# One-core graph layer, attention and routed experts: row scalings on ScalarE instead of GpSimd, and a reordered hand-over from the graph loop to attention

## The chip, the cores and the metric

The program runs on one core of one Trainium2 chip. The metric is the device time of one execution in microseconds; lower is better. The profile is of one execution; the other times are of executions without it.

## What is computed

The input x has 2048 rows of 256, adj is a symmetric 2048x2048 matrix of zeros and ones. A graph layer is applied to the normalised rows, then an attention block with eight heads over all 2048 rows, then a layer with eight experts of which each row takes two (capacity 410 rows each). All is float32.

```python
def gnn(x, adj):            # x: normalised rows
    gate_a = sigmoid(concat(adj @ x, x) @ Wa.T + ba)
    gate_b = sigmoid(concat(adj @ x, x) @ Wb.T + bb)
    h = x @ W_sa
    e = where(adj != 0, exp(-leaky_relu(s_left[:, None] + s_right[None, :], 0.01)), 0)
    x_a = (e / (e.sum(1, keepdims=True) + 1e-5)) @ h
    x_b = adj @ (x @ W_gcnb) + b_gcnb
    return sigmoid(gate_a * x_a + gate_b * x_b)

x = x + gnn(layernorm(x), adj)
z = layernorm(x)            # the block's residual input
x = x + block(z)            # block: z + attention(ln1(z)), then ln2 and the experts
```

The two layer norms in a row (of x and then ln1 of z) are folded: both are an affine map of the same row of x, with its mean and one of two factors.

## The kernel before

The program is written engine by engine, with each engine's instruction order laid out by hand and semaphores between the engines. 2048 rows are 16 tiles of 128. Before the loop, x is normalised and projected, and the adjacency rows are loaded by GpSimd (load_adj, L584) and turned by SyncE with a transposing DMA (turn_adj, L455) into adjT, four tiles (a chunk) at a time.

**Graph loop.** Four chunks c of four result tiles each; in each 16 groups jt (one per tile of source rows), 64 groups n in all. TensorE does 20 matmuls in a group (L807 to L825): two for each of four result tiles with G (the b branch, into banks B[4] to B[7]) and three with H (the a branch, with the weights e split into a high and a low half of float16, into B[0] to B[3]). The weights of a group come from ScalarE's exp_e(n) (L1189), VectorE's mask(n) (L1449), ScalarE's high_e(n) (L1197) and VectorE's low_e(n) (L1459). W has four buffers and E16 three, so high_e(n) and low_e(n) wait until TensorE is done with group n - 3. In iteration n ScalarE issues high_e(n + 1) and exp_e(n + 3) (L1207 to L1219), VectorE mask(n + 2) and low_e(n) (L1529 to L1550).

**After each chunk**, spread over the groups of the next: read_sums copies the banks out (ScalarE L1171, four copies of 128x257; VectorE L1466, four additions of 128x258), and TensorE's first group of the next chunk waits bank by bank for both. Then gate and tanh_gates make the gates, scale_gates scales them; GpSimd's gate_xb (L607) multiplies the four tiles of xb by their gate; VectorE's apply_gate (L1488), ScalarE's tanh_gnn and VectorE's make_x1 (L1495) give the new X; x1_stats and x1_var give mean and variance; GpSimd raises them to a power (inv_std2, L613), and makes Z (make_z, L621) and NB (make_nb, L628), the normalised rows with one and the other factor. NB lies where the adjacency rows of b < 4 were, so it waits for their last turning. GpSimd also splits the projection weights into halves (split_w, L636: three instructions 768 wide for each of two k), between chunk 1 and chunk 2.

**Hand-over.** After the last group: TensorE turns NB (turn_nb, L828), makes constant shifts (make_shifts), six of 16 projections of q and k (make_qk(m), QK_JOBS) and two of eight of v (make_v(i)), and make_vo, a constant row. ScalarE copies the turned rows' high half (high_h, L1222) and each projection (keep_qk, L1227, twice per projection; keep_v), VectorE the low half (low_h, L1522), GpSimd the low half of each projection (low_qk, L671), then adds a row to each tile of Z (bias_z). GpSimd is strictly in order: the rows of one chunk stand before the gate products of the next, and make_z(3) before low_qk(0).

**First maxima.** With the ring of 17 slots before attention (make_max, L911) the other ten projections and six make_v are interleaved, job j at slot SIDE_AT[j] (L384 to L389). SyncE then copies q and k into stacks in 60 small DMAs, 12 for each of five sets (L487 to L498), the first after low_qk(5). ScalarE's exponents (L1316) wait at indices 6, 10 and 14 for the last three sets, because their buffers lie over the sources.

Attention (16 units of 32 steps) and the experts are not touched.

## Time and profile before

| | us |
|---|---|
| runs: median of 3 (lowest to highest) | 948.87 (945.03 to 949.08) |
| profiled execution, time | 943.93 |
| its span | 942.1 |
| TensorE, VectorE, ScalarE, GpSimd busy | 837.2, 661.6, 541.4, 567.7 |
| mean granted clock of TensorE | 0.946 |

The span is from the first to the last instruction. PE is TensorE (PEld its weight loads), DVE VectorE, ACT ScalarE, POOL GpSimd, SP SyncE; a q behind an engine is its queue. PEclk is the granted clock as a share of 2.4 GHz. L and a number is a line of the kernel. In the timelines a row is: start, duration, engine, line, operation, output and inputs, count, and in brackets how long the engine idled before it and whom it waited for. Matmuls overlap each other, so a matmul's duration is longer than its distance to the next.

### The profile page before, as it was taken

The numbers are of one execution on the slowest core, as the hardware profiler recorded it, in microseconds if no ns is written. First come the engines' busy times: TensorE is split into PE (matmuls) and PEld (weight loads), VectorE is DVE, ScalarE is ACT, GpSimd is POOL, SyncE is SP. The second block draws the span as 40 slices with busy tenths as digits, with TensorE's granted clock in tenths as the row PEclk, the third lists the DMA queues.
The fourth block names the chain that finished last, engine by engine and source line by source line (L and its number), as shares of the span: only waits on it lengthen the run. The fifth ranks groups of instructions, "written<-read, shape, count | busy, mean of one in ns | idle before, by whom it ended". The sixth has DMA issues, their size and how long they took to land.

```text
span 942.1 us, 18526 instructions
## 1 busy us (share of the span) xinstructions
PE 837.2 (89%) x7366; PEld 477.1 (51%) x7366; DVE 661.6 (70%) x1082; ACT 541.4 (57%) x968; POOL 567.7 (60%) x360
## 2 busy tenths in 40 slices
PE   2979999797889999999999999999777548899994
PEld 1758888685344444444444444444444325455552
DVE  6856778666577888888888888887645646567561
ACT  2455656444656777677677767777323236476671
POOL 3330243948768999999999999999333455121122
PEclk9999999999988999999999999999879569899997
DMA  7999939000361000000020000000001255644410
GB/s 188 178 177 98 177 80 300 1 1 3 78 164 29 1 2 2 1 2 1 1 91 2 2 1 1 2 1 1 1 23 32 112 171 178 245 145 148 136 36 27
DMA packets 86059, 66.94 MB, mean 71 GB/s; under 512 B 50668, under 2 KB 78663, under 8 KB 85972
## 3 DMA queue, kind: packets, MB, share of 16 engines
q1 hardware_dynamic: 80724, 51.58, 21.6%
q0 software_dynamic: 5248, 14.16, 6.5%
q8 instruction: 59, 0.97, 0.4%
q14 instruction: 28, 0.23, 0.1%
HBM read 44.80 MB, written 16.39 MB: 65 GB/s over the span
## 4 chain that ended last, share of the span: by engine, by line
PE 73%; POOL 9%; DVE 7%; issue 5%; DMA 2%; ACT 2%; SPq 1%; POOLq 0%; DVEq 0%; ACTq 0%
PE B L941 14%; PE B L955 14%; PE wide L924 8%; PE B L1137 6%; PE wide L823 6%; PE wide L1123 5%; PE B L961 4%; PE B L820 4%; PE B L876 2%; PE wide L997 2%; POOL Z L625 2%; POOL R L633 2%; POOL moe_x L732 1%; PE B L778 1%; DMA T<-moe_in 1%
## 5 line engine op out<-in xcount | busy, mean ns | idle before, releaser
L1316 ACT ACTIVATE R<-B 128x512 f32<-128x512 f32 x512 | 275.2, 599 | 146.4 <-PE B L941 89.8
L1586 DVE TENSOR_REDUCE mx<-wide 128x2 f32<-128x1024 f32 x256 | 304.0, 1221 | 75.6 <-PE wide L924 74.2
L703 POOL TENSOR_TENSOR scratch<-scratch,R 128x1024 f32<-128x1024 f32 x135 | 318.5, 2359 | 17.6 <-ACT R L1316 8.2
L941 PE MATMUL B<-R 97*128 97x256 f16 x1024 | 160.6, 280 | 0.0
L955 PE MATMUL B<-R 128*32 128x256 f32 x2048 | 151.4, 395 | 0.0
L941 PEld LDWEIGHTS B<-R 97*128 97x128 f16 x1024 | 79.8, 99 | 101.2 <-ACT R L1316 49.1
L823 PE MATMUL wide<-R,scratch 128*128 128x257 f16 x768 | 128.1, 276 | 0.0
L820 PE MATMUL B<-R 128*128 128x258 f16 x512 | 99.5, 276 | 14.2 <-DVE scratch L1463 7.7
L739 POOL DMA_INDIRECT out_dram<-R x32 | 31.0, 968 | 115.3 <-DVE R L1727 107.6
L823 PEld LDWEIGHTS wide<-R,scratch 128*128 128x128 f16 x768 | 75.9, 99 | 10.5
L955 PEld LDWEIGHTS B<-R 128*32 128x32 f32 x2048 | 48.5, 110 | 60.0 <-ACT R L1316 32.0
L1455 DVE SCALAR_TENSOR_TENSOR scratch<-scratch,cap_j,R 128x512 f32<-128x512 f32 x64 | 50.9, 796 | 35.6 <-ACT scratch L1194 30.5
L1123 PE MATMUL wide<-T,R 128*128 128x410 f16 x384 | 74.6, 342 | 1.3 <-DVE T L1717 1.3
L1201 ACT ACTIVATE scratch<-scratch 128x512 f16<-128x512 f32 x64 | 40.5, 632 | 58.0 <-PE wide L823 46.2
L1137 PE MATMUL B<-R 128*128 128x410 f16 x384 | 70.1, 343 | 0.0
L1737 DVE TENSOR_TENSOR R<-R 128x410 f16<-128x410 f32 x64 | 37.5, 586 | 38.8 <-ACT R L1341 38.8
L1338 ACT ACTIVATE R<-wide,b1c 128x410 f32<-128x410 f32 x64 | 38.1, 595 | 42.1 <-PE wide L1123 39.9
L820 PEld LDWEIGHTS B<-R 128*128 128x128 f16 x512 | 50.0, 99 | 23.2 <-issue 8.6
L1137 PEld LDWEIGHTS B<-R 128*128 128x128 f16 x384 | 37.4, 99 | 30.0 <-issue 2.1
L1123 PEld LDWEIGHTS wide<-T,R 128*128 128x128 f16 x384 | 37.8, 99 | 28.3 <-issue 3.3
L611 POOL TENSOR_SCALAR R<-R,gt 128x256 f32<-128x256 f32 x16 | 17.4, 1103 | 53.6 <-DVE gt L1484 53.6
L961 PE MATMUL B<-R,onesf 128*32 128x256 f32 x664 | 49.5, 387 | 0.0
(175 smaller groups left out, 1117.9 us busy)
## 6 DMA issues: line engine op xcount, KB each, us to landing
R<-in_L_ffn_w_dram SPq DMA_DIRECT2D x16, 1024.0 KB, 7.3
R<-in_adj_dram POOLq DMA_DIRECT2D x16, 512.0 KB, 12.0
moe_x<-blank SPq DMA_DIRECT2D x1, 3212.5 KB
moe_in<-blank SPq DMA_DIRECT2D x1, 3200.0 KB
R<-moe_x SPq DMA_DIRECT2D x8, 385.5 KB
R<-scratch SPq DMA_DIRECT2D x24, 128.0 KB, 2.3
T<-moe_in SPq DMA_DIRECT2D x8, 384.0 KB
XI<-in_x_dram SPq DMA_DIRECT2D x4, 512.0 KB, 5.0
```

Source lines behind the costliest of these rows:

```text
L703: nc.gpsimd.tensor_tensor(p_sum[:, u % 2], PT[:, SUM_KT[0] % PTK, :] if i == 1 else p_sum[:, u % 2], PT[:, SUM_KT[i] % PTK, :], ALU.add).t ...
L820: mm(B[4 + i][:, 0:GW], adjT[:, c % 2, jt, i, :], G[:, q, jt, :], start=(jt == 0 and q == 0), stop=(jt == T - 1 and q == 1))
L823: ins = mm(B[i][:, 0:D + 1], E16[:, n % 3, r, rows_i], H[:, q, jt, 0:D + 1], start=(jt == 0 and k == 0), stop=(jt == T - 1 and k == 2))
L924: ins = mm(slot[:, j * BANK:(j + 1) * BANK], high_of(0, g)[hi, qs], high_of(1, g)[hi, ks], start=True, stop=True)
L941: ins = mm(B[SCORE_BANK[m % 3]][:, j * UQ:(j + 1) * UQ], k_stack[0:HROWS + 1, h, kt * P:(kt + 1) * P], q_stack[0:HROWS + 1, h, c * UQ:(c + ...
L955: ins = mm(B[6][h * DK:(h + 1) * DK, 0:UQ], V[:, kt, (4 * g + h) * DK:(4 * g + h + 1) * DK], PT[:, kt % PTK, h * UQ:(h + 1) * UQ], start=F ...
L961: ins = mm(B[6][h * DK:(h + 1) * DK, UQ:2 * UQ], onesf[:, :], src[:, h * UQ:(h + 1) * UQ], start=False, stop=last)
L1123: ins = mm(B[2 + m % 2][:, 0:CAP], w1_of[e % 2][:, a, k, f * P:(f + 1) * P], xeT[e % 2][:, b, k, :], start=(n == 0 and k == 0), stop=(n == ...
L1137: ins = mm(B[4 + d][:, 0:CAP], w2_of[e % 2][:, a, f, d * P:(d + 1) * P], hid[e % 2][:, b, f, :], start=(f == 0 and n == 0), stop=(f == FT ...
L1316: A(PT[:, kt % PTK, pair * 2 * UQ:(pair + 1) * 2 * UQ], B[SCORE_BANK[m % 3]], ACT.Exp, scale=SCALE).then_inc(p_made, 1)
L1455: v.scalar_tensor_tensor(out=W[:, n % 4, :], in0=W[:, n % 4, :], scalar=cap_j[:, jt:jt + 1], in1=adjT[:, c % 2, jt, :, :].rearrange("p i n ...
L1586: v.tensor_reduce(mx[:, :, :].rearrange("p (r j q) a -> p r q a j", r=2, j=2)[:, k // 8, k // 4 % 2, k % 4, :], slot_of(u, k)[:, :].rearra ...
```

## The change

1. gate_xb, make_z and make_nb move from GpSimd to ScalarE. gate_xb becomes a Copy with the gate as scale; the normalised rows become Identity with scale rstd and bias shift = -mean * rstd. VectorE makes minus_mean, GpSimd the product shift (two factors, four tiles) behind each power.
2. GpSimd's order is then: all adjacency loads, then inv_std2(c) for each chunk with split_w behind that of chunk 1, then low_qk. bias_z(t) waits for z_made on its own.
3. At a chunk's end ScalarE issues high_e and exp_e of the running iteration before read_sums, and VectorE reads an iteration later (jt 1 instead of 0). The steps that follow are one iteration later too. ScalarE's new steps stand at jt 4 (gate_xb), 10 (make_nb of the chunk before last) and 15 (make_z, and make_nb(2) at the end).
4. Behind the loop, TensorE's order is make_qk(2), turn_nb(2), make_qk(3), make_vo, make_v(1), turn_nb(3), make_qk(4), make_qk(5); make_vo writes B[6] instead of B[7] and waits for the copy of make_v(0). VectorE makes the first half of x1 before it reads the shifts. make_z(3) follows keep_qk(5) on ScalarE.
5. The side jobs begin at slot 1 instead of 0, and slot 15 has two.

```diff
...
         rstd = sb("rstd", [P, 2, T])
+        minus_mean = sb("minus_mean", [P, T])
+        shift = sb("shift", [P, 2, T])
         sc = sb("sc", [P, T, 2])
...
         x1_made = sem("x1_made")
+        shift_made = sem("shift_made")
         z_made = sem("z_made")
...
         SIDE_JOBS = [("qk", m) for m in range(EARLY, 16)] + [("v", i) for i in range(V_EARLY, T // 2)]
-        SIDE_AT = tuple(range(14)) + (15, 16)
+        SIDE_AT = tuple(range(1, 14)) + (15, 15, 16)
...
-            def gate_xb(c):
-
-                pool.wait_ge(gates_scaled, c + 1)
-                for i in range(QUAD):
-                    nc.gpsimd.tensor_scalar(xb[:, i, 0:D], xb[:, i, 0:D], gt[:, i, 7:8], None, ALU.mult).then_inc(xb_gated, 1)
-
             def inv_std2(c):
...
-            def make_z(c):
-
                 pool.wait_ge(rstd_made, n_var[0])
-                for t in range(c * QUAD, (c + 1) * QUAD):
-                    nc.gpsimd.tensor_scalar(Z[:, t, :], X[:, t, :], mv[:, t, 0:1], rstd[:, 0, t:t + 1],
-                                            ALU.subtract, ALU.mult).then_inc(z_made, 1)
-
-            def make_nb(c):
-
-                for b in range(QUAD):
-                    pool.wait_ge(adj_turned[b], 32)
-                for t in range(c * QUAD, (c + 1) * QUAD):
-                    nc.gpsimd.tensor_scalar(NB[:, t, :], X[:, t, :], mv[:, t, 0:1], rstd[:, 1, t:t + 1],
-                                            ALU.subtract, ALU.mult).then_inc(nb_made, 1)
+                nc.gpsimd.tensor_tensor(shift[:, :, ts], rstd[:, :, ts],
+                                        minus_mean[:, ts].unsqueeze(1).to_broadcast((P, 2, QUAD)), ALU.mult).then_inc(shift_made, 1)
...
                 load_adj(t)
+            for t in range(3 * QUAD, T):
+                load_adj(t)
             for c in range(CH):
-                gate_xb(c)
-                if c == 0:
-                    for t in range(3 * QUAD, T):
-                        load_adj(t)
                 inv_std2(c)
-                make_z(c)
                 if c == 1:
-                    make_nb(0)
                     for k in range(KT):
                         split_w(k)
-                if c == 2:
-                    make_nb(1)
-                    make_nb(2)
...
+                pool.wait_ge(z_made, t + 1)
                 nc.gpsimd.tensor_tensor(Z[:, t, :], Z[:, t, :], rows[:, 0, :], ALU.add).then_inc(z_biased, 1)
-            pool.wait_ge(z_made, T)
             for m in range(16):
...
                 pe.wait_ge(bv_spread, KT)
+                pe.wait_ge(v_kept, 1)
                 for k in range(KT):
-                    ins = mm(B[7][:, 0:D], bv_bc[:, k, :], wqkvo[:, 3, k, :], start=(k == 0), stop=(k == KT - 1))
+                    ins = mm(B[6][:, 0:D], bv_bc[:, k, :], wqkvo[:, 3, k, :], start=(k == 0), stop=(k == KT - 1))
                 ins.then_inc(vo_done, 1)
...
                 if i == 1:
+                    pe.wait_ge(shifts_kept, 1)
+                if i == 2:
                     pe.wait_ge(vo_kept, 1)
...
             make_v(0)
+            make_qk(2)
             turn_nb(2)
+            make_qk(3)
             make_vo()
-            make_qk(2)
             make_v(1)
-            for m in range(3, 5):
+            turn_nb(3)
+            for m in range(4, 6):
                 make_qk(m)
-            turn_nb(3)
-            make_qk(5)
...
+            def gate_xb(c):
+
+                act.wait_ge(gates_scaled, c + 1)
+                for i in range(QUAD):
+                    A(xb[:, i, 0:D], xb[:, i, 0:D], ACT.Copy, scale=gt[:, i, 7:8]).then_inc(xb_gated, 1)
+
+            def make_z(c):
+
+                act.wait_ge(shift_made, c + 1)
+                for t in range(c * QUAD, (c + 1) * QUAD):
+                    A(Z[:, t, :], X[:, t, :], ACT.Identity, bias=shift[:, 0, t:t + 1], scale=rstd[:, 0, t:t + 1]).then_inc(z_made, 1)
+
+            def make_nb(c):
+
+                for b in range(QUAD):
+                    act.wait_ge(adj_turned[b], 32)
+                act.wait_ge(shift_made, c + 1)
+                for t in range(c * QUAD, (c + 1) * QUAD):
+                    A(NB[:, t, :], X[:, t, :], ACT.Identity, bias=shift[:, 1, t:t + 1], scale=rstd[:, 1, t:t + 1]).then_inc(nb_made, 1)
+
             def tanh_gnn(c, h):
...
                 c, jt = divmod(n, T)
-                if c > 0 and jt == 0:
-                    read_sums(c - 1)
                 if 0 <= n + 1 < GROUPS:
...
                     exp_e(n + 3)
-                if c > 0 and jt == 1:
+                if c > 0 and jt == 0:
+                    read_sums(c - 1)
+                if c > 0 and jt == 2:
                     tanh_gates(c - 1)
+                if c > 0 and jt == 4:
+                    gate_xb(c - 1)
                 for h in range(2):
-                    if c > 0 and jt == 6 + h:
+                    if c > 0 and jt == 7 + h:
                         tanh_gnn(c - 1, h)
+                if c > 1 and jt == 10:
+                    make_nb(c - 2)
+                if c > 0 and jt == 15:
+                    make_z(c - 1)
+                    if c == CH - 1:
+                        make_nb(c - 1)
             act.wait_ge(bias_in, 160)
...
             high_h(0)
+            gate_xb(CH - 1)
             tanh_gnn(CH - 1, 0)
...
             keep_v(0)
+            keep_qk(2)
             high_h(2)
-            keep_qk(2)
+            keep_qk(3)
             keep_v(1)
-            for m in range(3, 5):
+            high_h(3)
+            for m in range(4, 6):
                 keep_qk(m)
-            high_h(3)
-            keep_qk(5)
+            make_z(CH - 1)
...
                 settle()
+                step(v.tensor_scalar(minus_mean[:, ts], mv[:, ts, 0], -1.0, None, ALU.mult))
                 step(v.tensor_scalar(veps[:, 1, ts], mv[:, ts, 1], 1.0 + EPS, EPS * EPS, ALU.mult, ALU.add))
...
                     continue
-                if jt == 0:
+                if jt == 1:
                     read_sums(c - 1)
                     gate(c - 1)
-                if jt == 2:
+                if jt == 3:
                     scale_gates(c - 1)
                 for h in range(2):
-                    if jt == 4 + h:
+                    if jt == 5 + h:
                         apply_gate(c - 1, h)
-                    if jt == 8 + h:
+                    if jt == 9 + h:
                         make_x1(c - 1, h)
-                    if jt == 9 + h:
+                    if jt == 10 + h:
                         x1_stats(c - 1, h)
-                if jt == 11:
+                if jt == 12:
                     x1_var(c - 1)
...
             apply_gate(CH - 1, 1)
+            make_x1(CH - 1, 0)
             dve.wait_ge(shifts_done, 1)
...
                             ALU.add).then_inc(shifts_kept, 1)
-            make_x1(CH - 1, 0)
             make_x1(CH - 1, 1)
...
             low_h(2)
+            low_h(3)
             dve.wait_ge(vo_done, 1)
-            v.tensor_tensor(rows[:, 0, :], B[7][:, 0:D], rows[:, 0, :], ALU.add).then_inc(vo_kept, 1)
-            low_h(3)
+            v.tensor_tensor(rows[:, 0, :], B[6][:, 0:D], rows[:, 0, :], ALU.add).then_inc(vo_kept, 1)
...
             def read_max(u, k):
```

## Rows read from the trace of the kernel before

**Rows 1.** The page: busy time by engine; the chain's shares by engine.
```profile
PE 837.2 (89%) x7366; PEld 477.1 (51%) x7366; DVE 661.6 (70%) x1082; ACT 541.4 (57%) x968; POOL 567.7 (60%) x360
...
PE 73%; POOL 9%; DVE 7%; issue 5%; DMA 2%; ACT 2%; SPq 1%; POOLq 0%; DVEq 0%; ACTq 0%
```

**Rows 2.** Windows: stretch, length, busy (count) PE PEld DVE ACT POOL, PEclk, DMA, GB/s.
```profile
96.17:133.24 37.07, 35.52 (x320) 31.11 (x320) 28.64 (x59) 21.88 (x39) 15.59 (x13) 1.00 0.61 115
...
170.31:213.71 43.40, 37.51 (x320) 31.82 (x320) 29.48 (x55) 19.57 (x35) 29.35 (x23) 0.96 0.00 1
213.71:243.39 29.68, 21.25 (x121) 13.13 (x122) 16.18 (x43) 14.40 (x29) 20.80 (x18) 0.89 0.02 2
```

**Rows 3.** Timeline at the second chunk boundary.
```profile
133.24 1.22 ACT L1177 ACTIVATE R<-wide 128x257 f32<-128x257 f32 x4 [3.10 <-PE wide L823]
...
133.92 0.38 PE L820 MATMUL B<-R 128*128 128x258 f16 x2 [0.72 <-ACT R L1177]
...
137.11 0.38 PE L820 MATMUL B<-R 128*128 128x258 f16 x2 [0.83 <-DVE scratch L1463]
```

**Rows 4.** Timeline of the last chunk's first third.
```profile
176.63 1.66 POOL L650 TENSOR_TENSOR R<-scratch,R 128x768 f16<-128x768 f32 x1
...
176.82 2.03 DVE L1455 SCALAR_TENSOR_TENSOR scratch<-scratch,cap_j,R 128x512 f32<-128x512 f32 x1
...
184.64 0.70 DVE L1492 SCALAR_TENSOR_TENSOR R<-R,gt 128x256 f32<-128x256 f32 x1 [3.37 <-POOL R L611]
...
187.65 0.38 PE L820 MATMUL B<-R 128*128 128x258 f16 x2 [3.50 <-ACT scratch L1201]
...
190.06 0.64 PE L820 MATMUL B<-R 128*128 128x258 f16 x2
```

**Rows 5.** Timeline, ScalarE and VectorE in the undisturbed group before the second boundary.
```profile
128.90 0.63 ACT L1201 ACTIVATE scratch<-scratch 128x512 f16<-128x512 f32 x1 [0.96 <-PE wide L823]
...
130.18 0.75 DVE L1455 SCALAR_TENSOR_TENSOR scratch<-scratch,cap_j,R 128x512 f32<-128x512 f32 x1 [0.85 <-ACT scratch L1194]
...
130.85 0.68 DVE L1463 SCALAR_TENSOR_TENSOR scratch<-scratch 128x512 f16<-128x512 f32 x1
```

**Rows 6.** Groups of ScalarE's instructions: busy us, mean ns, idle before.
```profile
L1194 ACT ACTIVATE scratch<-R,neg_sr 128x512 f32<-128x512 f32 x64 | 45.4, 711 | 0.0
...
L1177 ACT ACTIVATE R<-wide 128x257 f32<-128x257 f32 x16 | 4.9, 392 | 15.3 <-PE wide L823 15.3
...
L1162 ACT ACTIVATE scratch<-scratch 128x256 f16<-128x256 f32 x1 | 0.4, 405 | 0.0
```

**Rows 7.** Timeline of the hand-over.
```profile
215.60 1.06 ACT L1225 ACTIVATE T<-wide 128x512 f16<-128x512 f32 x2
...
218.50 3.62 POOL L611 TENSOR_SCALAR R<-R,gt 128x256 f32<-128x256 f32 x4
...
222.94 1.47 PE L890 MATMUL B<-R,T 128*128 128x256 f16 x12
...
224.25 1.04 PE L842 MATMUL wide<-identf,R 128*128 128x128 f32 x8
...
226.32 1.67 POOL L618 TENSOR_TENSOR rstd<-veps,half 128x8 f32<-128x8 f32 x1 [4.20 <-DVE veps L1519]
...
227.87 1.13 PE L861 MATMUL B<-wqkvo,scratch 128*128 128x256 f32 x4 [2.58 <-DVE scratch L1568]
...
228.10 5.03 POOL L625 TENSOR_SCALAR Z<-XI,mv,rstd 128x256 f32<-128x256 f32 x4
...
228.83 1.46 PE L876 MATMUL B<-T,R 128*128 128x512 f16 x6
...
239.89 2.72 PE L876 MATMUL B<-T,R 128*128 128x512 f16 x6 [2.34 <-ACT T L1225]
```

**Rows 8.** SyncE's stack DMAs (ns min/median/max), and the exponent that waits for them.
```profile
L497 SPq DMA_DIRECT2D R<-scratch x24: 523/592/602, 245.3 to 284.0; - x24
...
286.37 1.58 ACT L1316 ACTIVATE R<-B 128x512 f32<-128x512 f32 x3 [2.49 <-DMA R<-scratch]
```

## The prediction

> **What bounds the kernel now.** I read the page's busy shares and its chain first, then the windows by stage, then the timeline inside the two stages that the change touches, then the prices of like instructions. TensorE is busy 89% of the span, and the chain that ends last is 73% TensorE, but 9% of it is GpSimd [rows 1]. So most of the kernel cannot gain from a lighter GpSimd; the reader has to find where GpSimd is in the chain. Those pieces lie between 158 us and 235 us: the second half of the graph loop and the hand-over to the attention part.
>
> The graph loop has four chunks of 16 groups. Chunks 1 and 2 take 37.07 us each, of which TensorE is busy 35.52; the last takes 43.40 [rows 2], which is 6.33 more for the same 320 matmuls. The hand-over, from the loop's last matmul to the first attention maximum, takes 29.68 us with TensorE busy 21.25, part of it at a granted clock below full (0.89) [rows 2].
>
> The 1.55 us that chunks 1 and 2 lose are two waits at the boundary: 0.72 for the reads of the sums and, a group later, 0.83 for the low half from VectorE, which stood behind those reads [rows 3]. There are three such boundaries.
>
> The last chunk's further 6.33 us come from GpSimd. It runs the rows of chunk 1 and the weights' split first, so the gate products L611 are late: VectorE waits 3.37 us for the first, until 184.64, its next mask and low half come late, and TensorE waits 3.50 us at 187.65. After that wait a pair of matmuls takes 0.64 us instead of 0.38, which is the 1.2 GHz level in place of 2.4, for some 3 us [rows 3, 4]. Besides, masks on VectorE that meet a 768 wide GpSimd instruction take up to 2.03 us instead of 0.75; it starts at 176.82, inside L650, and ends at 178.85, 0.56 after L650 does [rows 4, 5]. Those two effects make the 6.33.
>
> In the hand-over GpSimd is busy with earlier rows until 218.50, and only then makes the gate products (3.62 us). VectorE's x1 and its variance hang on them, then the power (1.67), then 5.03 us of Z rows, and behind these GpSimd's low halves of the projections, for which ScalarE's copies have to wait. What TensorE gets last is a late transposition copy and a projection at the half clock, 2.72 us where the same six matmuls took 1.46 before [rows 7].
>
> **The change part by part.** *Gate products on ScalarE.* No row has ScalarE's Copy with a scale from memory on 128x256 from SBUF. L1162 is a 128x256 copy from SBUF, 0.405 us; L1194 (0.711, with a bias operand per partition) against the 512 wide copy at 128.90 (0.63, without) says that one such operand adds 0.08 [rows 5, 6]. So 0.49. Four reads of 128x257 take 1.22 together though one has 0.39 [rows 3, 6], so 0.12 of each lies over the next; I take 0.10, and 1.65 us for four. The bounds: 0.41 each without the operand's cost, 0.71 each as the 512 wide one. GpSimd's four took 3.62 [rows 7].
>
> *Normalised rows on ScalarE.* Identity with two operands per partition: 0.405 + 2 x 0.08 = 0.57, less 0.10, four in 1.95 us. Up to the last loop group there are seven blocks: three gate products (4.95 us), make_nb twice (3.9) and make_z twice (3.9), 12.75 us in all; make_z(2) and make_nb(2) are issued when ScalarE has no further group to make, 3.9 us inside the last 4.4. What hides them: in each 2.20 us group ScalarE has 0.96 idle, and the low half of the next group is complete at 131.53 while TensorE is free for it at 133.24 [rows 5]. A block of 1.95 less 0.96 delays the chain by 1.0 and leaves 0.7. So zero away from the boundaries. If that cover were gone, each block would cost its own length.
>
> The row shows 0.96 idle on ScalarE in a group [rows 5]. The Trainium skill, ScalarE: Activation LUTs, Rules for kernel authors, says to put adds and multiplications on VectorE, not on ScalarE. By that rule ScalarE is the wrong place for these rows, and the time would go the way of the slow rival below; by the row the sum stays as it is.
>
> *Boundaries.* Now high_e, exp_e, mask and low_e of one more group are queued ahead of the reads. The second wait, 0.83 (0.99 counting the missed start), goes. But VectorE's reads then stand behind an extra mask and low half. Work it out at 133.24: high_e could begin 2.2 after 128.90, at 131.10; exp ends at 132.35 (0.63 + 0.71 less overlap), mask (0.75) and low_e (0.68) end at 133.70; the reads begin 0.45 late instead of at once. That is -0.99 + 0.45 = -0.55 at the first boundary. At the second and third make_z stands in front too: everything moves by 0.85, reads 1.3 late, -0.99 + 1.3 = +0.3 each. Who waits for these reads: TensorE for its banks. A wait on GpSimd's shift product lies behind inv_std2, three groups (6.6 us) ahead; the power of eight columns takes 1.67 [rows 7] and the product of eight columns, which has no row, between nothing and the same; I take 0.5. It is not late with either.
>
> *GpSimd's queue.* Freed of rows and products, it loads the last four adjacency rows earlier, needed at the third boundary only, so nothing. split_w (two times three instructions; one takes 1.66 [rows 4], so some 10 us) now follows inv_std2(1) at once: from about 162.5 to 172.5, over the third boundary at about 169. VectorE's masks inside a chunk have the slack named above. At the boundary one of them may be held by up to 1.85; I take 0.6, so the third boundary is +0.9. The last chunk then has none of its 6.33.
>
> The row shows a mask begun 0.19 after L650 began that ended 0.56 after it ended. The Trainium skill, SBUF — State Buffer, Who interferes with whom, has it that a VectorE instruction with two SBUF inputs and a GpSimd instruction that reads SBUF exclude each other for the whole instruction. The trace agrees for the mask, whose 2.03 is such a hold. By the rule taken at its worst the third boundary would lose 1.85 in place of 0.6 and the total gain would be 1.3 smaller.
>
> Loop: -0.55 + 0.3 + 0.9 - 6.33 = -5.7 us. Bounds: -2.5, if each boundary also pays a full hold and the reads are late by a whole group's work, and -8.5, if no reads are late.
>
> *Hand-over.* Times from the loop's end at 213.71. high_h(0) ends at 3.0 [rows 7]; the four products follow until 4.7 instead of 8.4. VectorE's four apply_gate end at 5.9, tanh at 6.5, x1 at 7.5, stats and variance in time for a power at 10.0 instead of 12.6. It ends at 11.7, the last NB rows at 13.4, and low_qk starts at once, not behind 5.03 us of Z rows. TensorE's own sequence then sets the end: shifts, two projections, make_v(0) to 10.8 (as before), then make_qk(2) 1.46, turn_nb(2) 1.04, make_qk(3) 1.46, make_vo 1.13, make_v(1) 1.47, turn_nb(3) 1.04, make_qk(4) 1.46 [rows 7], with the gaps between them to 19.9, the copy and low half of the last transposition to 20.3, make_qk(5) to 21.8, its copy to 22.5. First maximum at 22.6 instead of 29.68: -7.1. Bounds: -3.5, if this sequence runs at the half clock for half of its length, and -8.5. make_z(3), 1.95, follows keep_qk(5); TensorE gives no side job in the first slot and its next result comes about 2.3 later, so it is hidden.
>
> *Side jobs.* Their number is the same; moving one from slot 0 to 15 fills a TensorE wait and lets the first scores come about 1 us sooner. But the exponent with index 14 waits 2.49 us for the last stacking DMA, and the 60 issues of about 0.59 are queued behind low_qk(5) [rows 8]. They move by the same 7.1 to 7.3, so the wait grows and I take 0 (bounds 0 and -1).
>
> Sum: -5.7 - 7.1 = -12.8. Nothing later depends on absolute time. The profiled execution would go from 942.1 span and 943.93 to 929.3 and 931.1. The median of the runs shown is 948.87, 4.9 above the profiled one; the forecast of the median is 948.87 - 12.8 = 936. Half a percent, 4.7 us, is about what a measurement can tell from no change.
>
> **Rivals.** *One of the two gains is lost.* Either the hand-over runs at the half clock (about 9 us of matmuls between 10.8 and 19.9 doubled eats the 7.1), leaving -5.7 and 943, or split_w and late reads eat the loop's gain, leaving -7 to -8 and 941. For it: the clock was 0.89 in the old hand-over and some projections ran at half speed [rows 2, 7]. Against: TensorE's holes there become shorter.
>
> *More than forecast.* No late reads and the extra 1 us from the side jobs: -8.5 - 8.5 = -17, 932.
>
> *It does little.* The low halves, the stack DMAs or make_vo behind make_v(0) set the same hand-over by another wait, and reads are late by a full mask and low half each time: -3, 946.
>
> *Slower: ScalarE paces the loop.* Place: the seven blocks ahead of high_e and exp_e. If the 1.7 us slack before TensorE's need is not there, all 12.75 us are paid; and if each wait is followed by the half clock, as the 3.50 one was (6.33 - 3.50 - about 1.0 of contention leaves 1.8), 7 x 1.8 = 12.6 more. +25.4 - 12.8 = +12.6, 961. It decides as soon as one block is longer than 0.96 + 1.7 = 2.7 us; for it I have only that the two-pointer form has no row, against it the 0.57 worked out above.
>
> The rule of the Trainium skill's page ScalarE: Activation LUTs that was named above would lead to this rival.
>
> **How the numbers follow.** Forecast 0.58 (930 to 940), more 0.12, one gain lost 0.17, little 0.07, slower 0.06. The range reaches 928 to 944 and leaves out some 0.16. Faster by over 0.5% is below 944.1: 0.58 + 0.12 + most of 0.17 = 0.83; within 0.5% 0.11; slower 0.06.
>
> **What would show it.** Right: the last chunk near 37 us with no wait above 1 us; one wait per boundary of 1.2 to 2.2 us, on VectorE's read; masks over 1 us long only between 160 and 175; the first maximum 23 us behind the loop; no GpSimd Z row in the chain; ACT rows of 0.49 and 0.57. Wrong: waits of TensorE on L1201's successor in the middle of a chunk (slow rival); pairs of 0.64 in the hand-over (half clock); a wait for stacking DMAs longer by more than 1 us; a Copy or Identity of 256 columns above 0.7.

## The result, and the profile after

The changed kernel takes 932.41 us, the median of four executions (930.31 to 934.09), against 948.98 (945.03 to 950.28) for the kernel before beside it: a ratio of 0.986 with an interval from 0.982 to 0.990. Measured again later (changed_again, below) it was 0.992, 0.990 to 0.995. Both are gains. The profiled execution took 931.36 (before 943.93), its span is 929.6 (942.1).

The page, busy time and chain, answers to [rows 1]:

```profile
PE 834.9 (90%) x7366; PEld 477.7 (51%) x7366; DVE 663.2 (71%) x1086; ACT 561.8 (60%) x1012; POOL 514.7 (55%) x320
...
PE 77%; DVE 5%; issue 5%; SPq 4%; POOL 3%; DMA 2%; ACT 2%; POOLq 0%; ACTq 0%; DVEq 0%
```

ScalarE is busy for 20.4 us more, GpSimd for 53.0 less. GpSimd's share of the chain falls from 9% to 3%, and SyncE's queue has 4% where it had 1%: that is the first sign of what the prediction left out.

The windows of chunk 2, of the last chunk and of the hand-over answer to [rows 2]; the fourth line covers the start of the first attention unit:

```profile
97.00:133.50 36.50, 35.36 (x320) 31.15 (x320) 27.44 (x60) 25.47 (x48) 2.82 (x2) 1.00 0.31 59
...
170.80:208.30 37.50, 35.37 (x321) 31.15 (x320) 26.46 (x56) 25.72 (x50) 6.14 (x5) 1.00 0.00 1
208.37:229.44 21.07, 19.39 (x122) 13.08 (x122) 16.89 (x44) 16.36 (x33) 7.67 (x7) 0.92 0.03 4
...
256.00:267.00 11.00, 8.41 (x47) 3.59 (x46) 8.18 (x7) 6.13 (x12) 4.42 (x2) 0.73 0.64 151
```

The last chunk is 37.5 long instead of 43.4 and at full clock, and the hand-over 21.07 instead of 29.68.

The timeline of the changed kernel; the lines up to 173.70 are in the loop, the others in the hand-over and the first attention unit:

```profile
98.07 0.38 PE L799 MATMUL B<-R 128*128 128x258 f16 x2 [1.12 <-ACT R L1159]
...
106.07 1.70 ACT L1170 ACTIVATE R<-R,gt 128x256 f32<-128x256 f32 x4
...
130.28 2.06 ACT L1176 ACTIVATE Z<-XI,shift,rstd 128x256 f32<-128x256 f32 x4
...
135.44 0.38 PE L799 MATMUL B<-R 128*128 128x258 f16 x2 [2.01 <-DVE R L1481]
...
164.23 0.57 POOL L619 TENSOR_TENSOR shift<-rstd,minus_mean 128x8 f32<-128x8 f32 x1
...
167.71 1.65 POOL L636 TENSOR_TENSOR R<-scratch,R 128x768 f16<-128x768 f32 x1
167.78 2.12 DVE L1467 SCALAR_TENSOR_TENSOR scratch<-scratch,cap_j,R 128x512 f32<-128x512 f32 x1 [0.85 <-ACT scratch L1196]
...
172.92 0.38 PE L799 MATMUL B<-R 128*128 128x258 f16 x2 [2.11 <-DVE R L1481]
...
217.40 1.64 POOL L615 TENSOR_TENSOR rstd<-veps,half 128x8 f32<-128x8 f32 x1 [15.49 <-DVE veps L1532]
...
219.08 3.93 DVE L1586 TENSOR_SCALAR R<-XI,mv,rstd 128x256 f32<-128x256 f32 x4 [0.18 <-POOL rstd L615]
...
219.28 1.23 POOL L655 TENSOR_TENSOR R<-scratch 128x512 f16<-128x512 f32 x1
...
229.44 0.60 PE L906 MATMUL wide<-scratch,WG 32*128 32x512 f16 x4 [0.78 <-ACT scratch L1242]
...
265.78 4.03 ACT L1328 ACTIVATE R<-B 128x512 f32<-128x512 f32 x8 [1.91 <-DMA R<-WG]
...
273.62 2.56 ACT L1328 ACTIVATE R<-B 128x512 f32<-128x512 f32 x5 [3.81 <-DMA R<-scratch]
```

Four gate products took 1.70 and four rows 2.06 (four in a row overlap each other); no row of the kernel before had a price for either. TensorE waits once per boundary, 1.12, 2.01 and 2.11, and nowhere for half a microsecond inside a chunk. The power begins 9.0 after the first read of the last sums (208.37); before it began 12.6 after the loop's end [rows 7]. Exponent 14 waits 3.81 for the last stacking DMA, where it waited 2.49 [rows 8], and there is a new wait of 1.91 at exponent 6.

**Where the time went.** The marks are the first attention maximum and ScalarE's placing of a unit's maxima, one instruction per unit. First the kernel before, then the changed one:

```profile
273.38 1.01 ACT L1265 ACTIVATE R<-wide 1x1024 f16<-1x1024 f32 x1
299.16 1.01 ACT L1265 ACTIVATE R<-wide 1x1024 f16<-1x1024 f32 x1
```

```profile
258.02 1.01 ACT L1277 ACTIVATE R<-wide 1x1024 f16<-1x1024 f32 x1
286.11 1.01 ACT L1277 ACTIVATE R<-wide 1x1024 f16<-1x1024 f32 x1
```

The first maximum comes 13.95 sooner (243.39 to 229.44), the first of these marks 15.36 sooner, the second 13.05, the span's end 12.5. So the first scores come another 1.4 sooner (15.36 - 13.95). That goes with the side jobs' new places: from first maximum to first mark it is 28.58 here and 29.99 before, and 29.99 again in hand_order_back (below), which has the old places. The first attention unit, from the first mark to the second, gives back 2.3: it lasts 28.09 instead of 25.78. All later units last 25.54 in both.

**The clock.** Executions of one kernel differ here by their mean granted clock, and the slower ones have the lower clock. In the repeated measurement the changed kernel took 930.85 at a mean clock of 0.945 and 941.10 at 0.933, with four others between. So for experiments the medians are given with their intervals, but a difference of one or two microseconds is read from the stages of the profiled executions, in which the loop and the hand-over repeat within some 0.1 us where the granted clock falls at the same places. The part behind the second mark repeats less well: its instructions are the same in all fourteen profiles, and it lasted from 640.9 to 645.2 us (642.9 before, 643.5 changed).

### The profile page after: what moved, and what is told of

Same layout as the page of the kernel before. It is cut to its first block, busy times and chain, and to the rows that moved or that the text cites. A ratio compares the mean times of both kernels' runs of the same rounds, so it can differ in the third digit from the quotient of the medians.

```text
span 929.6 us, 18535 instructions
## 1 busy us (share of the span) xinstructions
PE 834.9 (90%) x7366; PEld 477.7 (51%) x7366; DVE 663.2 (71%) x1086; ACT 561.8 (60%) x1012; POOL 514.7 (55%) x320
## 4 chain that ended last, share of the span: by engine, by line
PE 77%; DVE 5%; issue 5%; SPq 4%; POOL 3%; DMA 2%; ACT 2%; POOLq 0%; ACTq 0%; DVEq 0%
PE B L923 14%; PE B L937 14%; PE wide L802 8%; PE wide L906 8%; PE B L1119 7%; PE B L799 6%; PE wide L1105 5%; PE B L943 4%; SPq L500 3%; PE B L856 2%; PE wide L979 2%; POOL moe_x L711 1%; PE B L757 1%; DMA T<-moe_in 1%; POOL moe_in L695 1%
## 5 line engine op out<-in xcount | busy, mean ns | idle before, releaser
L615 POOL TENSOR_TENSOR rstd<-veps,half 128x8 f32<-128x8 f32 x4 | 8.0, 1990 | 119.0 <-DVE veps L1532 119.0
L1750 DVE TENSOR_TENSOR R<-R 128x410 f16<-128x410 f32 x64 | 37.5, 586 | 39.7 <-ACT R L1353 39.6
```

## The experiments

Twelve runs, in three rounds of four; the first two rounds were on one chip (the kernel before there: medians 946.53 of 19 and 943.05 of 27) and the last on another (944.93 of 11). The last round holds changed_again, z14_split, last_turn_late and half_stack4. Each ratio is to the kernel before in the same round. Stages are from the profiled executions, in us: chunks from ScalarE's first read of one chunk's sums to that of the next, so that a chunk begins with TensorE's wait at the boundary; the hand-over from the last such read to the first maximum; the next column from there to the second mark.

| kernel | median (n) | ratio to before | chunks 2, 3, last | hand-over | maximum to second mark | span, clock |
|---|---|---|---|---|---|---|
| before | 948.98 (4) | | 37.07 37.07 43.45 | 29.63 | 55.77 | 942.1, 0.946 |
| changed | 932.41 (4) | 0.986, 0.982 to 0.990 | 36.48 37.37 37.53 | 21.07 | 56.67 | 929.6, 0.943 |
| changed_again | 937.54 (6) | 0.992, 0.990 to 0.995 | 36.48 39.05 37.53 | 21.04 | 56.46 | 929.0, 0.945 |
| rows_on_gpsimd | 937.33 (10) | 0.993, 0.989 to 0.998 | 36.48 36.48 39.75 | 27.28 | 57.91 | 938.0, 0.940 |
| gate_on_gpsimd | 933.12 (10) | 0.988, 0.984 to 0.992 | 36.48 39.05 37.62 | 20.68 | 56.78 | 930.9, 0.945 |
| hand_order_back | 934.45 (4) | 0.989, 0.983 to 0.995 | 36.49 37.37 37.53 | 26.14 | 55.83 | 933.1, 0.948 |
| rows_and_order_back | 941.98 (8) | 0.997, 0.993 to 1.001 | 36.48 36.48 39.75 | 28.08 | 58.46 | 940.8, 0.939 |
| loop_order_back | 932.22 (4) | 0.990, 0.982 to 0.997 | 37.06 37.69 37.12 | 21.04 | 56.58 | 928.1, 0.948 |
| z_at_14 | 931.47 (9) | 0.987, 0.984 to 0.991 | 36.48 36.48 39.19 | 21.05 | 62.20 | 936.8, 0.933 |
| z14_split | 936.23 (6) | 0.991, 0.988 to 0.994 | 36.48 36.48 40.61 | 19.61 | 56.39 | 930.8, 0.942 |
| stack4_on_gpsimd | 939.21 (10) | 0.995, 0.992 to 0.999 | 36.47 39.05 37.53 | 21.05 | 62.58 | 940.3, 0.936 |
| z14_stack4 | 937.37 (7) | 0.991, 0.986 to 0.996 | 36.47 36.48 39.20 | 21.06 | 60.13 | 935.6, 0.938 |
| last_turn_late | 935.54 (4) | 0.988, 0.985 to 0.991 | 36.48 39.05 37.53 | 23.49 | 56.50 | 934.8, 0.942 |
| half_stack4 | 932.90 (4) | 0.987, 0.985 to 0.990 | 36.48 37.38 37.53 | 21.05 | 56.05 | 929.7, 0.943 |

Where the loop is that of the changed kernel, chunk 3 is 37.37 or 39.05, as the granted clock stays up after the 2.0 us wait at its start or falls. The hand-over too holds stretches at the 1.2 GHz level. They add up to 3.4 us in the changed kernel, to about 6.8 in the kernel before, in rows_on_gpsimd, hand_order_back and rows_and_order_back, and to nothing in gate_on_gpsimd and z14_split. In the changed kernel the first two projections ran in such a stretch; first its row, then the same row and the hand-over's window in z14_split:

```profile
213.27 4.44 PE L856 MATMUL B<-T,R 128*128 128x512 f16 x12
```

```profile
216.13 2.75 PE L857 MATMUL B<-T,R 128*128 128x512 f16 x12
...
211.22:230.83 19.61, 18.08 (x122) 12.56 (x122) 16.86 (x44) 15.99 (x33) 7.38 (x7) 1.00 0.03 4
```

So the new hand-over is 21.07 with that stretch and 19.61 without it.

### Hand-over: rows on ScalarE, or TensorE's order?

**rows_on_gpsimd.** Only make_z and make_nb return to GpSimd, at their old places. The gate products and all orders stay.

```diff
-                if c > 1 and jt == 10:
-                    make_nb(c - 2)
-                if c > 0 and jt == 15:
-                    make_z(c - 1)
...
             for c in range(CH):
                 inv_std2(c)
+                make_z(c)                      # on GpSimd, as before
                 if c == 1:
+                    make_nb(0)
                     for k in range(KT):
                         split_w(k)
+                if c == 2:
+                    make_nb(1)
+                    make_nb(2)
```

> The changed kernel, but the rows Z and NB are made by GpSimd again (behind inv_std2, in the old order); the gate products stay on ScalarE. Theory (GpSimd's rows behind the loop hold the low halves of the projections, its gate products held the loop): the last chunk stays near 37.5 us, since no gate product stands behind the rows; the second and third boundary lose 1.1 us less each, no make_z being ahead of the reads. The hand-over, 21.1 us in the changed kernel, grows by 5 to 6 us, as low_qk(0) starts 5 us later behind make_z(3). Total 3 to 5 us slower than the changed kernel, 9 to 11 faster than before. Rival (the gate products' place alone made the gain): equal to the changed kernel within 1 us in the hand-over too.

The hand-over is 27.28, about as expected; the last chunk is 39.75, where 37.5 was expected. In the hand-over the four Z rows (5.10 in all) are back in front of the low halves; a timeline of this kernel:

```profile
213.18 1.09 PE L840 MATMUL wide<-identf,R 128*128 128x128 f32 x8 [1.47 <-POOL R L654]
...
223.69 5.10 POOL L646 TENSOR_SCALAR Z<-XI,mv,rstd 128x256 f32<-128x256 f32 x4
...
229.95 0.69 ACT L1258 ACTIVATE scratch<-B,cols 128x512 f32<-128x512 f32 x1 [3.87 <-POOL R L674]
```

ScalarE's copy of a projection waits 3.87 for GpSimd's low half. In the last chunk no gate product is queued on GpSimd any more, and yet it is 3.27 longer than chunk 3. The rows push the split into it, and the split beside the masks makes TensorE wait; the same kernel, last chunk:

```profile
183.13 0.38 PE L818 MATMUL B<-R 128*128 128x258 f16 x2 [0.53 <-DVE scratch L1487]
...
184.89 1.69 POOL L636 TENSOR_TENSOR R<-scratch,R 128x768 f16<-128x768 f32 x1
185.00 2.12 DVE L1479 SCALAR_TENSOR_TENSOR scratch<-scratch,cap_j,R 128x512 f32<-128x512 f32 x1
...
187.87 0.38 PE L818 MATMUL B<-R 128*128 128x258 f16 x2 [2.38 <-ACT scratch L1222]
```

VectorE's instructions beside the split are long from 179.58 on: a mask of 1.35, a low half of 2.13 (0.68 alone), two gate steps of 2.17 together (0.87) and this mask of 2.12. They make two waits, 0.53 + 2.38 = 2.91. The other 3.7 of the old last chunk (43.45 - 39.75) goes with the queued gate products; some 1.7 of it is the half clock behind their wait, which did not follow the 2.38 here.

**gate_on_gpsimd.** The reverse: only gate_xb returns to GpSimd, ahead of inv_std2(c).

```diff
-                if c > 0 and jt == 4:
-                    gate_xb(c - 1)
...
             for c in range(CH):
+                gate_xb(c)                     # on GpSimd, as before
                 inv_std2(c)
```

> The changed kernel, but the gate products are made by GpSimd again, ahead of each inv_std2; the rows stay on ScalarE. Theory: GpSimd is free when the gates come, also in the last chunk (split_w ends 3 us before them), so the loop's chunks stay at 36.5, 37.4 and 37.5 us. In the hand-over the products take 3.7 instead of 1.7 us, x1 and its variance come 1.5 us later, and TensorE's own sequence hides most of it: hand-over 21.1 to 22.1 us. Total 0 to 1 us slower than the changed kernel. Rival (gate products on GpSimd were what cost the 6 us of the last chunk, whatever stands before them): last chunk 40 us or more, total 4 us or more slower.

The loop's chunks are those of the changed kernel, so there the gate products' own move gains nothing once the rows are off GpSimd's queue. The hand-over is 20.68, which looks 0.4 shorter, but it ran at full clock throughout. Against z14_split's 19.61, also at full clock, it is 1.1 longer: the four products delay the power and the NB rows, and TensorE waits 0.68 for these at 226.57. So the move is worth about 1.1 in the hand-over; in the medians (933.12 and 932.41) that cannot be told.

**hand_order_back.** Rows and gates on ScalarE, but behind the loop the order of before: TensorE's (shown) and ScalarE's, VectorE's with it, make_vo's bank and the side jobs' places.

```diff
             make_v(0)
-            make_qk(2)
             turn_nb(2)
-            make_qk(3)
             make_vo()
+            make_qk(2)
             make_v(1)
-            turn_nb(3)
-            for m in range(4, 6):
+            for m in range(3, 5):
                 make_qk(m)
+            turn_nb(3)
+            make_qk(5)
```

> The changed kernel with the old order of projections behind the loop and the old side-job slots; rows and gate products stay on ScalarE. Theory (GpSimd's queue was the bound of the hand-over, TensorE's order only secondary): hand-over 22 to 24 us instead of 21.1, first stacking DMA 1 to 3 us later, total 1 to 3 us slower than the changed kernel. Rival (TensorE's order made the gain): hand-over 27 us or more, total 6 us or more slower.

I had expected 22 to 24; it took 26.14. The timeline of this kernel shows two steps:

```profile
219.32 3.06 DVE L1583 TENSOR_SCALAR R<-XI,mv,rstd 128x256 f32<-128x256 f32 x4 [0.18 <-POOL rstd L615]
...
223.97 1.48 PE L869 MATMUL B<-R,T 128*128 128x256 f16 x12 [1.67 <-DVE rows L1587]
...
231.26 2.72 PE L855 MATMUL B<-T,R 128*128 128x512 f16 x6 [2.34 <-ACT T L1232]
```

make_v(1) waits 1.67 for the constant row, which on VectorE lies behind the four NB rows and a low half. Then the last transposition has only one projection behind it, so that projection waits 2.34 for ScalarE's copy and then runs at the half clock (2.72 for six matmuls that take 1.46 at full).

**rows_and_order_back.** Both edits at once; only the gate products stay on ScalarE.

> The changed kernel with two things undone: the rows Z and NB are made by GpSimd, and the projections behind the loop have the old order and slots. The gate products stay on ScalarE. With rows alone undone the hand-over took 27.28 us, with the order alone undone 26.14, with neither 21.07. Theory (two chains end in the hand-over, GpSimd's rows ahead of the low halves, and a sequence on TensorE that puts make_v(1) behind make_vo's copy and the last transposition behind two projections; each alone is enough to bound it): 28 to 30 us, far less than 21.07 + 6.2 + 5.1 = 32.4. Rival (the two effects add): 32 us or more.

28.08, and in total all but equal to the kernel before (0.997, 0.993 to 1.001). Together the four make a square: 28.08 with neither; 27.28 with the order alone (-0.8); 26.14 with ScalarE's rows alone (-1.9); 21.07 with both (-7.0). Part of the -7.0 is the clock: the first three have 6.8 us at half speed in their hand-over, the last 3.4. If each such stretch costs half its length (an estimate, which for the last agrees with z14_split's 19.61), the square at full clock is 24.7, 23.9, 22.7 and 19.4, so -0.8, -2.0 and -5.3. Neither edit is worth much by itself, as if two chains of like length ended there and each hid the other's gain; the waits for GpSimd above and for the copy below are such two.

**last_turn_late.** The new order, but the last transposition one projection later.

```diff
+            make_qk(4)
             turn_nb(3)
-            for m in range(4, 6):
-                make_qk(m)
+            make_qk(5)
```

> The changed kernel with one step of TensorE's order put back: turn_nb(3) and ScalarE's high_h(3) behind make_qk(4), as before; the rest of the new order stays. Theory (of the 5.07 us that the whole old order costs, most is the wait of 2.34 us ahead of make_qk(5) and its six matmuls at half clock, 2.72 against 1.46): hand-over 23.5 to 25 us instead of 21.1. Rival (make_v(1) behind make_vo's copy on VectorE is what costs): 21 to 22.5 us.

23.49, so 2.4 of the order's 5.07 is this one place; more, since the stretch at half clock early in the hand-over is missing here, and against z14_split's 19.61 it is 3.9. TensorE's row in this kernel:

```profile
231.16 2.13 PE L856 MATMUL B<-T,R 128*128 128x512 f16 x6 [2.34 <-ACT T L1235]
```

The same wait of 2.34 is back, and the clock falls behind it (2.13). The rest of the 5.07 includes the 1.67 for the constant row.

### Loop: the boundaries and the last chunk

**loop_order_back.** The reads stand ahead of the next group's weights again, and the later steps one group sooner.

```diff
+                if c > 0 and jt == 0:
+                    read_sums(c - 1)
                 if 0 <= n + 1 < GROUPS:
                     high_e(n + 1)
                 if n + 3 < GROUPS:
                     exp_e(n + 3)
-                if c > 0 and jt == 0:
-                    read_sums(c - 1)
```

> The changed kernel with the loop's old order: the sums are read in the iteration with jt 0, on ScalarE ahead of high_e and exp_e, and the steps behind them one iteration earlier. Theory: each boundary loses 1.87 us again; the reordered one loses 1.28, 2.17 and 2.33. So chunk 1 is 0.6 us longer (37.07), chunks 2 and 3 are 0.3 to 0.5 shorter; total within 0.5 us of the changed kernel: the order is worth nothing here. Rival (the order ahead of the reads made the loop's gain): 3 us or more slower.

Chunk 2 is 0.58 longer, chunk 3 0.32, the last one 0.41 shorter: the new order's worth in the loop is 0.5. At each of the first two boundaries the two waits of before are back (0.72 and 0.83) in place of one, and the total cannot be told from the changed kernel's (0.990 and 0.986).

**z_at_14.** make_z(c - 1) one group sooner, so that it no longer stands before the boundary's reads.

```diff
-                if c > 0 and jt == 15:
+                if c > 0 and jt == 14:
                     make_z(c - 1)
```

> The changed kernel with make_z one group earlier (iteration 14 instead of 15), so that it isn't ahead of the last high_e and exp_e before a chunk's end. Theory (make_z delays the reads at the second and third boundary): TensorE's wait there falls from 2.01 and 2.11 to about 1.1 us, chunks 2 and 3 are 36.5 and 36.7 us instead of 37.37 and 37.53, total 1.5 us faster than the changed kernel. Rival (the reads are late for another reason, or make_z now waits for GpSimd's shift and holds the group before): 0 or slower.

The second boundary's wait falls from 2.01 to 1.12 and chunk 3 from 37.37 to 36.48: the 0.89 is make_z in front of the reads. The third still waits 2.11, now for the split alone (z14_split below takes that away too), and here the clock fell after it; TensorE's rows of this kernel:

```profile
172.05 0.38 PE L799 MATMUL B<-R 128*128 128x258 f16 x2 [2.11 <-DVE R L1481]
172.60 0.38 PE L799 MATMUL B<-R 128*128 128x258 f16 x2
173.26 0.64 PE L799 MATMUL B<-R 128*128 128x258 f16 x2
174.34 0.64 PE L799 MATMUL B<-R 128*128 128x258 f16 x2
175.41 0.64 PE L799 MATMUL B<-R 128*128 128x258 f16 x2
176.47 0.38 PE L799 MATMUL B<-R 128*128 128x258 f16 x2
```

Three pairs at 0.64, the 1.2 GHz level, make this last chunk 1.7 longer (39.19 for 37.53).

**z14_split.** As z_at_14, and the split waits for the gates of chunk 3, which puts it into the last chunk.

```diff
                 if c == 1:
+                    pool.wait_ge(gates_scaled, CH - 1)
                     for k in range(KT):
                         split_w(k)
```

> make_z in iteration 14, and GpSimd's split of the weights held until the gates of chunk 2 are scaled, so that it does not run over the third boundary. Theory (at that boundary the split holds VectorE's mask and so the reads: 2.1 us of waiting though make_z is out of the way): the third boundary falls to 1.1 us as the second did; chunks 36.5, 36.5 and 36.5 to 37.5 (the split now meets masks inside the last chunk), 1 to 2 us faster than the changed kernel. Rival (the split costs the last chunk as much as it saves at the boundary): last chunk 38 us or more, as in the kernel with rows on GpSimd (39.75).

Here the rival was right. The third boundary falls to 1.12, as the split no longer lies over it, but the last chunk takes 40.61, 4.13 more than chunk 3. TensorE's row in this kernel:

```profile
187.42 0.59 PE L800 MATMUL B<-R 128*128 128x258 f16 x2 [2.29 <-ACT scratch L1204]
```

Behind this wait the clock falls, which is about 1.7 of the 4.13; the wait itself is most of the rest. Even without the clock the split costs about 2.4 inside a chunk, where it meets two masks (2.19 at 179.82, 2.12 at 184.54), more than over a boundary. (The hand-over is 1.4 shorter in that run because its clock stayed at 1.00.)

### First attention unit: what is given back

**stack4_on_gpsimd.** The last set of 12 stacking DMAs is issued by GpSimd, behind bias_z, not by SyncE.

```diff
-                for i, (s, g, c0, c1, made) in enumerate(STACKS):
+                for i, (s, g, c0, c1, made) in enumerate(STACKS[:4]):
...
+            for j in range(4):                 # on GpSimd
+                for r, part in enumerate(...):
+                    nc.gpsimd.dma_start(...).then_inc(stacked[4], 16)
```

> The changed kernel, but the 12 DMAs of the last of the five stacks are issued by GpSimd behind its last row, not by SyncE. Theory (SyncE's stream of 60 issues sets when the exponent with index 14 may run; ScalarE waits 3.81 us for it): that wait falls to under 1.5 us, the exponent comes 40.5 to 42 us behind the first maximum instead of 44.2, total 2 to 4 us faster. Rival (TensorE or the DMA engines bound this stretch anyway): the exponent comes earlier, but the total changes by less than 1 us.

A miss: the median is 939.21, 7 us above the changed kernel's first one, and exponent 6 now waits 7.87. SyncE's queue in this kernel, then the exponent:

```profile
262.02 5.62 SPq L500 DMA_DIRECT2D R<-WG  x4
267.68 4.42 SPq L500 DMA_DIRECT2D R<-R  x2
...
275.02 4.03 ACT L1335 ACTIVATE R<-B 128x512 f32<-128x512 f32 x8 [7.87 <-DMA R<-WG]
```

GpSimd issued its 12 from 261.15 to 267.1, and in the same time an issue of SyncE's took 1.4 to 2.2 in place of 0.6. The DMA engines were at 0.83 of their time and 185 GB/s (259 to 270) where the changed kernel, as far behind its first maximum, has 0.64 and 151 (256 to 267). So more was moved, but by both queues at once, and the set that is needed first came later.

**z14_stack4.** This edit and z_at_14 together.

> Both of the above. Theory: the two lie in different stretches and add up: 3.5 to 5.5 us faster than the changed kernel, some 927 us against its 932.4. Rival: one is given back later; under 2 us.

937.37 where 927 was expected. The stages are those of the two parts: 36.48 for chunk 3, a wait of 6.14 at exponent 6. From the first maximum to the second mark it is shorter than in stack4_on_gpsimd alone (60.13 for 62.58), as the wait is.

**half_stack4.** Only 6 of the last 12 stacking DMAs are issued, and the scores that need the others read other rows, so part of the scores is of wrong data.

```diff
-                    for j in range(4):
+                    for j in range(2 if i == 4 else 4):
...
-                    pe.wait_ge(stacked[4], 16 * 12)
+                    pe.wait_ge(stacked[4], 16 * 6)
```

> The changed kernel with 6 of the 12 DMAs of the last stack left out; the second half of attention takes heads 4 and 5 in the place of 6 and 7 in the q operand, so part of the computation is not done. Theory (the last of 60 stack DMAs releases the exponent with index 14, at 44.2 us behind the first maximum, after a wait of 3.81): the exponent comes at 40.5 to 41.5 us, its wait under 1 us. Rival (the wait is for something else, or the DMA engines, not the count of issues, set the landing): 43 us or more.

ScalarE's exponents in this kernel:

```profile
265.38 4.03 ACT L1328 ACTIVATE R<-B 128x512 f32<-128x512 f32 x8 [1.62 <-DMA R<-WG]
...
269.71 0.60 ACT L1328 ACTIVATE R<-B 128x512 f32<-128x512 f32 x1 [0.31 <-PE B L923]
```

ScalarE's wait of 3.81 is gone and exponent 14 runs 40.47 after the first maximum instead of 44.18, but the second unit's mark is only 0.6 sooner (56.05 for 56.67). The windows of the changed kernel, then those of this one, say why:

```profile
267.00:277.00 10.00, 9.61 (x60) 3.04 (x63) 3.87 (x5) 5.85 (x12) 8.58 (x5) 0.61 0.55 123
277.00:287.00 10.00, 10.00 (x129) 4.40 (x118) 7.65 (x8) 6.43 (x11) 7.78 (x4) 1.00 0.01 2
```

```profile
267.00:277.00 10.00, 10.00 (x66) 3.47 (x65) 4.54 (x4) 6.47 (x13) 9.45 (x5) 0.63 0.17 38
277.00:287.00 10.00, 10.00 (x122) 4.53 (x122) 7.53 (x8) 6.10 (x11) 7.25 (x4) 1.00 0.01 2
```

TensorE is busy in both for nearly all of the ten microseconds, at a granted clock of 0.61 and 0.63. With the wait gone it still does its work at little over half speed, so TensorE sets the end of this unit and ScalarE's 3.81 was mostly slack.

**changed_again.** The changed kernel, unedited, in the last round.

> The changed kernel once more, unedited. Theory (the total's spread between executions of one kernel is TensorE's granted clock in the first attention unit, which was 0.73, 0.61 and then 1.00 in the stretches of 10 us from 256 us on in the changed kernel's profile, and stayed at 0.50 until 287 us in the one with make_z at 14): loop chunks 36.5, 37.4, 37.5 and hand-over 21.1 within 0.1 us of the first profile, except for a chunk that half clock follows, and all other difference of the span in the stretch from the first scores to 30 us behind them. Rival: the stages before differ too.

Its stages up to the second mark repeat, apart from the 1.7 in chunk 3. Behind that mark it took 2.6 less than the first profile (640.9 for 643.5), which the expectation had not allowed for: not all of the difference lies in the first attention unit. Its median is 5.1 above the first one; five of six executions had a mean clock of 0.940 or less, against 0.942 and 0.943 in the first measurement. So the gain of a measurement lies between 7 and 17 us with the clock that the runs happened to get, and it is 12.6 and 13.1 for the two profiled executions (943.93 less 931.36 and 930.85).

## Why the prediction was right, and which terms were off

The forecast was 936.0 for the median and 931.1 for the profiled execution, the range 928 to 944. Measured were 932.41 and 931.36, and 937.54 in the second measurement. That the first median lies 3.6 below the forecast, at the number of the rival "more than forecast" (932), is luck: it is 16.6 below four executions of the kernel before that themselves took long (median 948.98, against 946.53, 943.05 and 944.93 in the later rounds), and the -17 of that rival did not come in the stages. The sum of 12.8 came out at 12.5 by the spans; that it is so near is luck too, as it came from other terms whose misses cancel: the loop gave -6.1 (all four chunks, 154.30 to 148.24) for -5.7, and began 0.7 later (60.13 for 59.46); the hand-over gave -8.6 for -7.1; what follows it, taken as 0, cost 1.45.

- **Prices.** Gate products 1.65 for four: measured 1.70. Rows 1.95 for four: 2.06. Shift product 0.5: between 0.20 and 0.57. Power 1.67: 1.64 to 2.08. Near enough; the form with two operands per partition had no row before, and the bound from below and above was enough.
- **ScalarE's blocks cost nothing inside a chunk.** Right: no wait of TensorE above half a microsecond within any chunk of the changed kernel. The rival "ScalarE paces the loop" is out. The Trainium skill, ScalarE: Activation LUTs, Rules for kernel authors, wants adds and multiplications on VectorE; here the row is 0.51 each on ScalarE and falls into its idle time, so the rule does not decide this case.
- **First boundary -0.55, second +0.3.** Measured -0.59 and +0.30. z_at_14 shows the mechanism: make_z ahead of the reads is 0.89 of the second one (I had 0.85).
- **Third boundary +0.9, of it 0.6 for the split.** Mis-sized: the last chunk is only 0.16 longer than chunk 3, so the split added 0.2. The hold was real, the mask at 167.78 took 2.12 instead of 0.75, but it lay beside make_z on ScalarE, which had delayed the reads already. z_at_14 takes make_z away and the wait is still 2.11: each hides the other. The Trainium skill, SBUF — State Buffer, Who interferes with whom, has a VectorE instruction with two SBUF inputs contend with a GpSimd instruction that reads SBUF; the mask's end, 0.54 after GpSimd's (169.90 and 169.36), agrees with it. Not every such pair shows it: the mask at 163.38, inside the power's 162.08 to 164.15, took its usual 0.75.
- **Last chunk -6.33.** Measured -5.92 with the third boundary in it (43.45 to 37.53), against -5.43 forecast. Its parts were given as 3.50 of wait, 1.8 of clock and 1.0 of contention, with the gate queue behind the first two. As a reading of that one trace it holds (the 1.0 is mainly a wait of 0.85 at 179.59), but as causes it does not: with the gate products out of the queue the split beside the masks still costs 3.3 (rows_on_gpsimd), or 2.4 and a half clock (z14_split). So contention is not a small term that comes on top, and the gate queue is worth the other 3.7 at most.
- **Hand-over -7.1.** Right in its mechanism, mis-sized by 1.5: 21.07, not 22.6, and by 3.0 at full clock (19.61). TensorE's sequence up to make_qk(4) was to last until 19.9 after the loop's end; that projection ran at 225.36 for 1.46, so it was over at 18.5, 1.4 sooner. The 19.9 is 10.8 plus the whole durations of the seven steps (9.06), but each overlaps the next: from make_qk(2) at 218.85 to the end of make_qk(4) they took 7.97. That TensorE's own sequence sets the end is shown by last_turn_late, where one exchange in it moves the end by 2.4 or more. What I left unsaid is that this needs both edits: each alone is worth 0.8 and 1.9 of 7.0. Also missed: the four NB rows take 3.93 on VectorE (1.6 before), as they now meet GpSimd's low halves; hidden in the new order, in the chain in hand_order_back.
- **Side jobs and stacking DMAs 0 (bounds 0 and -1).** This is the step that failed. The side jobs do bring 1.4, but then the first attention unit lasts 2.3 longer, so that the second mark comes +0.9 later, counted from the first maximum. I had looked only at the one wait at exponent 14; the text named "a wait for stacking DMAs longer by more than 1 us" as a sign of error, and it came: 3.81 for 2.49, with a new 1.91 at exponent 6. SyncE's 60 issues start 8.6 sooner, counted from the loop's end (22.94 for 31.49), but the first mark comes 10.0 sooner (8.6 and the 1.4 of the side jobs). Taking half of the last set away moved the second mark by 0.6. Most of the rest is TensorE's clock: behind the first mark it falls in both kernels, to 0.50, but stays there longer in the changed one. First the kernel before, then the changed one:

```profile
277.25:287.45 10.20, 10.15 (x51) 3.68 (x51) 6.96 (x6) 6.45 (x14) 9.48 (x5) 0.50 0.71 164
```

```profile
261.10:274.70 13.60, 12.37 (x59) 3.89 (x57) 7.75 (x7) 7.32 (x16) 11.82 (x5) 0.50 0.72 164
```

3.4 us more at half speed cost 1.7 (an estimate: half of them), which with the 0.6 makes the 2.3; half_stack4, with the same 13.6 at half speed and no wait at exponent 14, lasts 27.47 between the marks, 1.7 more than before. hand_order_back, with the old places, has 10.2 and 25.84 like the kernel before. The new wait at exponent 6 does not start the fall: it begins at 263.87, and the clock is down from 261.1 on. Why the clock stays down longer is open.
- **Nothing later depends on absolute time.** Nearly right: units 2 to 16 last the same 25.54; another 0.55 is lost between the second mark and the end (13.05 to 12.5), which is less than two profiles of the changed kernel differ there (2.6).

No version that was run beats the changed kernel beyond doubt. z_at_14 saves 0.89 in chunk 3, as do the two kernels that contain it, but its ratio, 0.987 (0.984 to 0.991), cannot be told from 0.986.

## What to carry to other kernels

Find in the chain which engine's queue is late, then ask what stands in that strictly ordered queue ahead of what others wait for: moving the work that stood in the way (the normalised rows) gave the loop's gain and, with the new order, the hand-over's; moving the gate products too was worth nothing in the loop and about 1.1 in the hand-over. Where two kernels are compared by a stage, see first that its granted clock is the same in both. A change of engine and a change of order can each be worth little and together much, so price them as a pair and follow the second chain after the first is cut. After a gain ahead of it, recheck the next stage's transfers and TensorE's clock in it: work that now starts sooner meets both.

## What the runs showed that I had not expected

- A wait of 2.0 to 2.1 us of TensorE was followed by the 1.2 GHz level in some executions and not in others of the same code: chunk 3 is 37.37 in one profiled execution of the changed kernel and 39.05 in another. Behind a wait of 1.12 at a boundary chunk 3 is 36.48 in every profile that has one.
- The granted clock in the first attention unit differed between executions with like waits. z_at_14 has waits of 1.19 and 3.79 for the stacks and the changed kernel 1.91 and 3.81, but z_at_14's unit lasts 33.61 and the other's 28.09. Windows of z_at_14:

```profile
267.00:277.00 10.00, 9.62 (x48) 2.91 (x47) 4.17 (x4) 5.90 (x13) 9.33 (x5) 0.50 0.56 126
277.00:287.00 10.00, 10.00 (x60) 3.16 (x64) 5.27 (x6) 4.53 (x9) 4.47 (x3) 0.50 0.01 2
```

- In those lines TensorE is held at half speed for 20 us, while it was back at 1.00 from 277 on in the changed kernel. That is 5.5 us between executions of kernels whose code is the same there, more than any edit of the loop's order is worth.
- A second DMA queue slowed the first: with 12 issues on GpSimd, SyncE's took 1.4 to 2.2 each instead of 0.6.
